# The mixer tile's chain of engines spread over two sorting steps

**Profile.** One profiled execution on the slowest core, in us unless ns is written; L12 is line 12 of the kernel. 1 busy time (PEld: TensorE's weight loads), 2 busy tenths in 40 slices (PEclk: granted clock), 3 DMA queues, 4 the chain that ended last, 5 costly groups with the idle time before them and its releaser, 6 DMA issues. The chain is left out here.

```text
span 5310.1 us, 90553 instructions
## 1 busy us (share of the span) xinstructions
PE 4365.3 (82%) x16662; PEld 2527.7 (48%) x16663; DVE 3805.9 (72%) x7885; ACT 3107.2 (59%) x10117; POOL 3467.3 (65%) x3589
## 2 busy tenths in 40 slices
PE   4889888787777778768888888888888898873898
PEld 3666555565655556523333333333333333353566
DVE  8666666678787878857778777877777777647223
ACT  5454333466666676446666666666666666664322
POOL 4777777766666666767777777777777777613500
PEclk9999999999999999979999999999999999985899
DMA  4444444433333333356666666666666666761000
GB/s 132 139 155 154 149 150 148 137 116 117 117 117 120 113 119 113 114 162 201 207 201 208 201 205 200 208 205 203 205 204 203 205 206 203 180 153 35 28 16 25
DMA packets 442958, 806.73 MB, mean 152 GB/s; under 512 B 160388, under 2 KB 264452, under 8 KB 442886
## 3 DMA queue, kind: packets, MB, share of 16 engines
q0 software_dynamic: 164352, 453.97, 27.2%
q1 hardware_dynamic: 278534, 351.92, 21.5%
HBM read 543.29 MB, written 262.28 MB: 152 GB/s over the span
## 5 line engine op out<-in xcount | busy, mean ns | idle before, releaser
L1199 POOL DMA_INDIRECT region_c<-y_d,scratch x1808 | 1767.4, 978 | 613.6 <-issue 467.5
L531 POOL DMA_INDIRECT sorted_d<-scratch x1616 | 1586.0, 981 | 703.6 <-issue 521.8
L1303 PE MATMUL bank<-region_c,scratch 128*128 128x512 f32 x3616 | 1702.4, 614 | 337.1 <-DVE region_c L1263 221.3
L1303 PEld LDWEIGHTS bank<-region_c,scratch 128*128 128x128 f32 x3616 | 666.9, 193 | 1362.9 <-issue 1152.5
L1279 ACT ACTIVATE bank<-region_c,scratch 128x64 f32<-128x64 f32 x3616 | 1040.4, 304 | 231.9 <-DMA region_c<-y_d,scratch 223.4
L1000 PE MATMUL bank<-scratch 128*128 128x256 f32 x3232 | 920.8, 410 | 197.2 <-ACT scratch L856 98.9
L1000 PEld LDWEIGHTS bank<-scratch 128*128 128x128 f32 x3232 | 598.3, 199 | 488.7 <-DVE scratch L622 181.8
L1225 DVE TENSOR_TENSOR region_c<-region_c,scratch 128x512 f32<-128x512 f32 x452 | 313.0, 692 | 529.2 <-DMA region_c<-y_d,scratch 529.2
L1287 ACT ACTIVATE acc<-bank 128x512 f32 x452 | 269.9, 597 | 596.8 <-PE bank L1305 596.0
L1279 ACT ACTIVATE scratch<-region_c,scratch 128x64 f32<-128x64 f32 x1808 | 603.9, 334 | 0.0
L1305 PE MATMUL bank<-acc,ident 128*128 x904 | 461.6, 592 | 0.0
(11 more groups left out here) (299 smaller groups left out, 6191.0 us busy)
## 6 DMA issues: line engine op xcount, KB each, us to landing
scratch<-sorted_d SPq DMA_DIRECT2D x452, 524.0 KB, 3.7
region_c<-y_d,scratch POOLq DMA_INDIRECT x1808, 2.9
sorted_d<-scratch POOLq DMA_INDIRECT x1616, 2.7
region_c<-conv_d SPq DMA_DIRECT2D x49, 384.0 KB, 3.8
conv_d<-acc SPq DMA_DIRECT2D x72, 256.0 KB, 2.1
scratch<-in_a_dram SPq DMA_DIRECT2D x101, 64.0 KB
y_d<-acc SPq DMA_DIRECT2D x49, 128.0 KB
sc_d<-acc SPq DMA_DIRECT2D x49, 128.0 KB
```

Source lines behind the costliest of these rows:

```text
L531: pool.indirect_dma_start(e.sorted_d, bass.IndirectOffsetOnAxis(ap=idx[:, slot:slot + 1], axis=0), rows[:, slot], None).then_inc(put[slot] ...
L1199: pool.indirect_dma_start(y[k][:, t], None, e.y_d, bass.IndirectOffsetOnAxis(ap=pay[k][:, t, DST:DST + 1].bitcast(U32), axis=0)).then_inc( ...
L1303: pe.matmul(banks[k][:, :], hot[k][:, t], msg[k][:, t], start=(t == 0), stop=False)
```

**Timings so far.**

- median of 3 runs: 5314.33 us (5303.87 to 5336.78)
- the profiled execution's own time: 5312.34 us
- its span in the profile: 5310.1 us
- PE (TensorE) busy: 4365.3 us, 82%
- DVE (VectorE) busy: 3805.9 us, 72%
- ACT (ScalarE) busy: 3107.2 us, 59%
- POOL (GpSimd) busy: 3467.3 us, 65%
- mean granted TensorE clock: 0.952 of full speed

**Task.**

```python
h = relu(batchnorm(conv1d(logmap0(proj(xn)), w_qkv)))     # 768 channels
t = logmap0(proj(expmap0(h)))
s = conv1d(conv1d(t, w_dw, groups=768), w_pw, groups=24)
t2 = logmap0(proj(expmap0(concatenate([t, s]))))          # 1536 channels
q, k, v = split(t2.reshape(16, 96), 3)                    # 16 groups of 32
q, k = relu(q), relu(k)
out = q * v * k.sum(-1) / (v + 1e-15)                     # sequence length is 1
ft = conv1d(logmap0(proj(expmap0(out))), w_res) + b_res
fx = proj(expmap0(ft))
```

**Change tried.** Each tile's chain gets 32 places instead of 16: places 0 to 15 in the tile's own step and 16 to 31 in the next one, each right behind the next tile's place with the same position. Waits count accordingly. The load of the next tile stands at place 6, the store at place 31. The first two tiles stand ahead of the loop, and the last tile's second half is in the first step without a tile. The cores of the diff (the semaphore counts that go with them are in it):

```diff
     def mixed(t, ahead):
         def extra(j):
-            mix(t, 2 * j, ahead)
-            mix(t, 2 * j + 1, ahead)
+            for p in (2 * j, 2 * j + 1):
+                mix(t, p, ahead)
+                if not isinstance(t, int) or t:
+                    mix(t - 1, 2 * HALF + p, True)
         step(t + MIX0, extra)
 
     mixed(0, True)
-    with eng.Fori(1, NT - 1) as t:
+    mixed(1, True)
+    with eng.Fori(2, NT - 1) as t:
         mixed(t, True)
     mixed(NT - 1, False)
-    for i in range(REST0, NI):
+
+    def ending(j):
+        rest(0, j)
+        mix(NT - 1, 2 * HALF + 2 * j, False)
+        mix(NT - 1, 2 * HALF + 2 * j + 1, False)
+
+    step(REST0, ending)
+    for i in range(REST0 + 1, NI):
         step(i, lambda j: rest(i - REST0, j))
...
             def mix(t, p, ahead):
-                if p == 0 and (not isinstance(t, int) or t):
-                    store_mix(t - 1)
-                if p == 4 and ahead:
+                if p == 6 and ahead:
 
                     sp.wait_ge(m_done, 4 * t + 4)
                     load_mix(t + 1)
-
-            def rest(n, j):
-                if n == 0 and j == 0:
-                    store_mix(NT - 1)
+                if p == 31:
+                    store_mix(t)
...
             def mix(t, place, ahead):
-                if place == 5:
+                if place == 10:
                     keys_values(t)
-                if place == 6:
+                if place == 11:
                     dve.wait_ge(mv, LINKS * t + 1)
                     mark(dve.tensor_reduce(ks, kr, AX.X, ALU.add))
-                if place == 7:
+                if place == 13:
                     factor(t)
-                if place in (8, 9, 10):
-
-                    part = den[:, (0, 6, 11)[place - 8]:(6, 11, GROUPS)[place - 8]]
+                if place in (15, 17, 19):
+
+                    n = (place - 15) // 2
+                    part = den[:, (0, 6, 11)[n]:(6, 11, GROUPS)[n]]
                     mark(dve.reciprocal(part, part))
-                if place == 11:
+                if place == 21:
                     attention(t)
...
             def mix(t, place, ahead):
-                if 1 <= place <= 4:
-
-                    bank, at, w = ((wide, 0, 512), (narrow, 512, 256), (wide, 768, 512), (narrow, 1280, 256))[place - 1]
-                    act.wait_ge(m_done, 4 * t + place)
-                    if place == 1:
+                if place in (2, 4, 7, 8):
+
+                    n = (2, 4, 7, 8).index(place)
+                    bank, at, w = ((wide, 0, 512), (narrow, 512, 256), (wide, 768, 512), (narrow, 1280, 256))[n]
+                    act.wait_ge(m_done, 4 * t + (n + 1))
+                    if n == 0:
                         free(act, cat_used, t)
                     act.activation(cat[:, at:at + w], bank[:, 0:w], ACT.Copy).then_inc(m_out, 1)
-                if place == 3:
+                if place == 6:
                     act.wait_ge(m_out, 4 * t + 2)
                     square(0)
-                if place == 5:
+                if place == 9:
                     act.wait_ge(m_out, 4 * t + 4)
                     square(1).then_inc(m_sq, 1)
-                if place == 6:
+                if place == 11:
                     act.wait_ge(m_sq, t + 1)
 
                     act.activation(r2[:, 1:2], n2[:, 0:1], ACT.Sqrt, bias=n2[:, 1:2])
                     act.activation(r2[:, 0:1], n2[:, 0:1], ACT.Sqrt).then_inc(nrm, 1)
-                if place in (10, 11) and ahead:
-                    relu(t + 1, place - 10)
-                if place == 13:
+                if place in (13, 14) and ahead:
+                    relu(t + 1, place - 13)
+                if place == 27:
                     act.wait_ge(t_done, t + 1)
                     act.activation(attT.rearrange("p a b -> p (a b)"), wide[:, :], ACT.Copy).then_inc(aT, 1)
-                if place == 14:
+                if place == 24:
                     act.wait_ge(att_rdy, t + 1)
                     act.activation(squares_o, att, ACT.Square, accum_out=col(o2, t)).then_inc(o2_rdy, 1)
-                if place == 15:
+                if place == 31:
                     act.wait_ge(res, t + 1)
...
             def mix(t, place, ahead):
-                if place in (0, 1):
-
-                    bank, chunks = ((wide, range(4)), (narrow, range(4, NCH)))[place]
+                if place in (0, 2):
+
+                    bank, chunks = ((wide, range(4)), (narrow, range(4, NCH)))[place // 2]
...
-                        free(pe, aT, t)
+                        free(pe, aT, t - 1)
...
-                        free(pe, r_out, t)
+                        free(pe, r_out, t - 1)
...
-                if place in (2, 3):
-
-                    bank, chunks = ((wide, range(4)), (narrow, range(4, NCH)))[place - 2]
+                if place in (5, 6):
+
+                    bank, chunks = ((wide, range(4)), (narrow, range(4, NCH)))[place - 5]
...
-                if place == 12:
+                if place == 25:
                     pe.wait_ge(att_rdy, t + 1)
-                    pe.wait_ge(m_out, 4 * t + 3)
+                    pe.wait_ge(m_out, 4 * t + (7 if ahead else 3))
...
-                if place == 14:
+                if place == 29:
                     pe.wait_ge(aT, t + 1)
-                    pe.wait_ge(m_out, 4 * t + 4)
+                    pe.wait_ge(m_out, 4 * t + (8 if ahead else 4))
```

More of the change, by code:

```diff
@@ L489, in mix @@
             def mix(t, p, ahead):
-                if p == 0 and (not isinstance(t, int) or t):
-                    store_mix(t - 1)
-                if p == 4 and ahead:
+                if p == 6 and ahead:
                     sp.wait_ge(m_done, 4 * t + 4)
                     load_mix(t + 1)
-            def rest(n, j):
-                if n == 0 and j == 0:
-                    store_mix(NT - 1)
-            sort_steps(sp, step, nothing, node, conv, norm, mix, rest)
+                if p == 31:
+                    store_mix(t)
+            sort_steps(sp, step, nothing, node, conv, norm, mix, nothing)
             for k in range(G7):
@@ L1080, in mix @@
                     mm.then_inc(m_done, 1)
-                if place in (2, 3):
-                    bank, chunks = ((wide, range(4)), (narrow, range(4, NCH)))[place - 2]
+                if place in (5, 6):
+                    bank, chunks = ((wide, range(4)), (narrow, range(4, NCH)))[place - 5]
                     if isinstance(t, int) and t == 0:
                         pe.wait_ge(mw_rdy, NCH)
-                    pe.wait_ge(m_out, 4 * t + (place - 1))
+                    pe.wait_ge(m_out, 4 * t + (place - 4))
                     for c in chunks:
```

**Estimate beforehand.** The prediction took a circle of waits, with no engine full, to hold the mixer steps. With a floor of 21.0 us a step, 2.8 us x 49 = 137 us gained gives 5180 us, range 5145 to 5240 for 8 in 10.

**Outcome.** Run time went down by 2.7%.

The changed kernel took 5176.77 us (median of 4 runs, 5167.96 to 5184.91) against 5310.54 us before (4 runs). The ratio is 0.9729, with a 95% interval of 0.9699 to 0.9759: faster by 2.7%, or some 134 us.

The account below looks back on a forecast made before the run.

Parts of the forecast that it names:

- waits in a circle: Mixer steps: VectorE waits for ScalarE's copy, TensorE for one-hots, GpSimd for VectorE's rows; steps 3.5 us longer, no engine full.
- The step that failed: Mixer steps: VectorE's 2.7 us wait at L716 makes one-hots late; TensorE waits 3.0 us, delaying the next mixer product.
- every link of the chain gets more slack: Mixer tile's chain: each link gets about one place of eight, some 2.5 us, more slack; no instruction is removed.
- VectorE's wait for ScalarE's last copy: At L716, VectorE waits for the mixer product's last copy: 100.6 us, or 2.7 us a step; should nearly vanish.
- The floor: Mixer step after the change: at most 21.1 us by VectorE, 21.2 or 20.3 by GpSimd; 21.0 us taken.
- The sum: Over the 49 mixer steps of sorting: 2.8 us x 49 = 137 us gained.
- The rival: ScalarE's load wait at L903, 1.3 us a step, grows by 1 us, closing a new circle: 5363 us; no separate chance.

**Why the time fell, and what the prediction had right and wrong.**

The main cause: before, each mixer step was as long as a circle of work over three engines, about 23.8 us, while GpSimd's 16 scatters of a step, some 1.0 us each with gaps of some 0.3 us, need only about 21 us. The change takes work out of that circle, and the step falls to 20.95 us. The kernel before shows the circle in its own timeline (start, duration, engine, line; in brackets the idle time before it and what ended it):

```profile
1503.38 0.43 DVE L716 TENSOR_SCALAR region_c<-region_c 128x512 f32<-128x512 f32 x1 [2.77 <-ACT region_c L926]
...
1515.00 0.69 DVE L744 TENSOR_TENSOR region_c<-region_c 128x512 f32<-128x512 f32 x1
...
1515.83 0.65 PE L1094 MATMUL bank<-ident,region_c 128*128 128x128 f32 x4 [1.73 <-DVE region_c L744]
...
1524.22 0.60 ACT L926 ACTIVATE region_c<-bank 128x512 f32<-128x512 f32 x1 [1.50 <-PE bank L1088]
...
1527.22 0.43 DVE L716 TENSOR_SCALAR region_c<-region_c 128x512 f32<-128x512 f32 x1 [2.78 <-ACT region_c L926]
```

VectorE works from its wait for ScalarE's last copy up to attention (L744), 12.5 us to the start of TensorE's transposes; TensorE from there to the next tile's products, 8.4 us; ScalarE up to its last copy, 3.0 us: 23.84 us from one L716 to the next. A second circle of nearly the same length, read in the timeline of a kernel with only the second half of the chain moved to the next step, runs from the same wait over attention to the rows that VectorE makes at j = 7, then over TensorE's first matmuls of the next step and over ScalarE's copies: 15.3, 5.2 and 3.0 us. The change cuts both. With the second half alone in the next step, which cuts only the first, the kernel took 5331 us against 5325 us and kept a step of 23.88 us. With VectorE's part at its later places as well, and all other first-half places as before, it took 5180 us, and the whole change 5177 us.

Point by point:

- That the step was held by waits in a circle and not by a full engine: right. With keys_values put back to its old place, close behind ScalarE's last copy, but the reciprocals and attention kept late, the kernel took 5190 us against 5331 us before; taking work out of the circle was enough.
- The step that failed: the prediction closed the circle through TensorE's wait for the one-hots, "its one-hots come late, and TensorE stands ... for them, which delays the next mixer product". In a kernel with only the second half of the chain moved to the next step that wait was 2.6 us a step; with the sum and the factor moved behind the one-hots as well it vanished from the window, and the kernel took 5315 us against 5324 us before, with the step still 23.88 us. The links that close the circle are attention and the rows of j = 7. The wait for the one-hots was TensorE's largest and yet slack: once it was gone, TensorE stood about as long for VectorE's rows (21.7 us more in 800) and for ScalarE's copy of att (55.1 us, none before that move).
- That the time came out although the circle was drawn wrongly is in part luck: the forecast added up what is left without the waits and not the length of the circle, and the change also moved the reciprocals and attention, which the prediction had not named as parts of the circle.
- The prediction gave as its reason that every link of the chain gets more slack. What counts are VectorE's later places, with the second half of the chain behind them; TensorE's and ScalarE's wider places in the first half gave nothing that shows, though ScalarE waited 93.0 us in 800 for products where those places were left tight.
- That VectorE's wait for ScalarE's last copy would nearly vanish: right, 132.9 us over the whole kernel before, none after.
- The floor: the prediction took 21.0 us a step, from GpSimd's scatters at their gaps and from VectorE's work less the wait; 20.95 us came out. Of the two candidates VectorE is ruled out: with its reciprocals cut to one column (most of the quotient left out) VectorE's busy time fell by 37 us in 300, and the sorting phase ended only 1.8 us earlier. That leaves GpSimd, whose idle time other engines end for only 12.8 us in 800; no run made its scatters shorter.
- The sum: 137 us were forecast, 134 us measured in the medians and 145 us at the end of the sorting phase in the two profiled executions.
- The rival, that the later load of the next tile would stall ScalarE: it did not come, since ScalarE's relu waits for no load in the window after (48.5 us in 900 before). The rival had the load two places later and its use only one and a half. Counted in the same places, the diff moves the load from 4 to 6 and the relu that uses it from 10 to 13, so the use moved further than the load.

**What to carry to other kernels.**

The largest waits in a list need not be the ones that set the time: follow the timeline from one wait to its own next occurrence and add up the legs; only work that stands in that loop counts, and work moved about within it gained nothing here. When a loop over engines is longer than what the busiest engine needs, take work out of it, here by letting the end of a tile's chain run a step later, behind what the next engine is waiting for. Then look for the engine whose idle time no other engine ends: it is the next floor, and more slack elsewhere brought nothing here.

**What was not expected of the hardware.**

GpSimd's scatters took 966 ns on average in the convolution stretch of the changed kernel (400 to 1000 us) and 1007 ns in its mixer steps, which is 16 x 0.041 = 0.7 us of a step. VectorE's busy share alone does not explain this. With keys_values back at its old place and the rest of VectorE's part late, VectorE was busy 270 us of 300 and the mean was 990 ns; with the second half of the chain in the next step and the one-hots ahead of the sum and the factor, it was busy 240 us of 300 and the mean was 1001 ns. What differs is the instruction of VectorE that a scatter starts in. The timeline of the changed kernel shows two that got longer (start, duration, engine, line):

```profile
1403.68 0.68 DVE L723 SCALAR_TENSOR_TENSOR region_c<-region_c 128x512 f32<-128x512 f32 x1
1403.76 1.44 POOL L537 DMA_INDIRECT sorted_d<-scratch  x1 [0.30 <-DVE scratch L628]
...
1409.19 0.49 DVE L737 TENSOR_SCALAR region_c<-region_c 128x512 f32<-128x512 f32 x1
...
1409.30 1.21 POOL L537 DMA_INDIRECT sorted_d<-scratch  x1 [0.30 <-issue]
```

The first scatter starts 0.08 us after a VectorE instruction of two operands from SBUF and takes 1.44 us where the plain one takes 0.96; the other starts within a TENSOR_SCALAR (L737) and takes 1.21 us. From 1200 to 1800 us of that kernel, 87 scatters started within a reciprocal of one operand, and all of them kept 0.96 to 0.97 us. The kernel before shows how the size of the effect follows the overlap, at a TENSOR_TENSOR of two operands from SBUF (L600):

```profile
1230.17 0.57 DVE L600 TENSOR_TENSOR scratch<-scratch 128x392 f32<-128x392 f32 x1
...
1230.56 1.02 POOL L531 DMA_INDIRECT sorted_d<-scratch  x1 [0.78 <-ACT scratch L856]
...
1325.55 0.57 DVE L600 TENSOR_TENSOR scratch<-scratch 128x392 f32<-128x392 f32 x1
...
1325.74 1.21 POOL L531 DMA_INDIRECT sorted_d<-scratch  x1 [0.58 <-issue]
...
1397.10 0.57 DVE L600 TENSOR_TENSOR scratch<-scratch 128x392 f32<-128x392 f32 x1
...
1397.16 1.34 POOL L531 DMA_INDIRECT sorted_d<-scratch  x1 [0.45 <-issue]
```

The more of the VectorE instruction is left when the scatter starts, the longer the scatter: with 0.18, 0.38 and 0.51 us left it took 0.06, 0.25 and 0.38 us more than 0.96 us. The Trainium skill, on the page "SBUF — State Buffer", section "Who interferes with whom", says that a VectorE instruction with two SBUF inputs contends with a GpSimd instruction that reads SBUF, and that with VectorE in a 2-port mode whoever issues first has the shared pair of ports for the whole instruction while the other is blocked. These scatters agree with it: each of the five starts second and is longer by what is left of VectorE's instruction less 0.12 to 0.13 us. Whether the TENSOR_SCALAR ran in a 2-port mode is not shown. No run here took the overlap away by itself, so the cause is read from the traces and not shown by an experiment.
